# Two-layer graph attention: the identity's load moved ahead of adj's, and the unread products of the first graph laid out anew

## The edit

The load of the identity goes out ahead of the first load of adj. The five products ahead of the f2 turn are gone, sixteen behind it become 17, fourteen behind the last aggregation become 23, and five are new behind the x1 turn. Three ticks of two tables are set otherwise; the order of the steps on TensorE stays as it was.

```diff
--- before.py
+++ after.py
@@ -95,10 +95,10 @@
 FIRST_MASK_BACK = (-160,)
 FIRST_LEAKY = (-155, -153, -153, -153)
 FIRST_BIAS = (-154,)
-FIRST_PROJECT_QK = (-45, -43, -44, -42, -19, -14, -10, -6)
+FIRST_PROJECT_QK = (-47, -45, -46, -44, -19, -14, -10, -6)
 SECOND_LOAD_ADJ = (-230,)
 SECOND_MASK_FRONT = (-228,)
-SECOND_TURN_F2 = (-168,)
+SECOND_TURN_F2 = (-171,)
 LAST_BUT_ONE_TURN_Y = (242, 243)
 LAST_BUT_ONE_STATS_2 = (246, 250)
 LAST_BUT_ONE_APPLY = (283, 284)
@@ -369,10 +369,10 @@
             for tick in TICKS:
                 for g, n in due(AT_LOAD_X, tick, B):
                     load_x(g)
+                if tick == WEIGHTS_IN - 1:
+                    sp.dma_start(ident[:], eye).then_inc(ident_in, 16)
                 for g, n in due(AT_LOAD_ADJ, tick, B, [(1, SECOND_LOAD_ADJ)]):
                     load_adj(g)
-                if tick == WEIGHTS_IN - 1:
-                    sp.dma_start(ident[:], eye).then_inc(ident_in, 16)
                 if tick == WEIGHTS_IN:
                     sp.dma_start(gate_b[:], bg).then_inc(bias_in, 16)
                     load_weights()
@@ -399,7 +399,6 @@
                     mm(ps_t[0][:, 0:P], ident[:], ident[:], start=True, stop=True)
 
             pe.wait_ge(ident_in, 16)
-            keep_going(5)
 
             def split_mm(dst, pairs, start=True, stop=True):
                 for n, (a, c) in enumerate(pairs):
@@ -452,7 +451,7 @@
                                 ident[:])
                 last.then_inc(f2_rows, 1)
                 if g == 0:
-                    keep_going(16)
+                    keep_going(17)
 
             def turn_recip(g, half):
                 pe.wait_ge(rec_wide, 2 * g + half + 1)
@@ -532,7 +531,7 @@
                 if g == 0 and t == 2 and part == 1:
                     last.then_inc(tile_agg, 1)
                 if g == 0 and n == 2 * NT - 1:
-                    keep_going(14)
+                    keep_going(23)
 
             def gate_x(g, n):
                 oh, kt = divmod(n, 2)
@@ -588,6 +587,8 @@
                 for t in range(NT):
                     last = turn(misc[BANK_X1[kt]][:, t * P:t * P + P], hx[:, t, kt * P:kt * P + P], ident[:])
                 last.then_inc(x1_turned, 1)
+                if g == 0 and kt == 1:
+                    keep_going(5)
 
             def project_qk(g, m):
                 n, kt = divmod(m, 2)
```

## The computation

```python
# layer 0
h = x @ W_fc.T;  f1 = h @ a1;  f2 = h @ a2
s = where(adj == 0, -1e9, leaky_relu(f1[:, None] + f2[None, :], 0.2))
x = layernorm(x + elu(softmax(s) @ x))
# layer 1, 8 heads of 32
q, k, v = x @ Wq.T, x @ Wk.T, x @ Wv.T
c = softmax(where(adj != 0, q @ k.T / sqrt(32), -inf)) @ v
g = sigmoid(concat(c, x) @ Wg.T + bg)
out = layernorm(x + g * x + (1 - g) * c)
```

## The kernel as it stood

| what | before |
|---|---|
| median of 3 runs | 973.91 us (973.62 to 974.55) |
| the profiled execution: its own time | 973.1 us |
| the profiled execution: its span | 971.3 us |
| PE busy | 938.6 us (97%) |
| DVE busy | 865.9 us (89%) |
| ACT busy | 788.9 us (81%) |
| POOL busy | 282.5 us (29%) |

### One profiled run, no edit

How to read it: one execution, slowest core, us unless ns; L and a number is a source line. 1 busy time by engine, 2 the same in 40 slices (tenths; PEclk the granted TensorE clock), 3 DMA queues, 4 the chain that set the end, 5 groups by cost and what they waited for, 6 DMA issues and landing times. The chain is left out here.

```text
span 971.3 us, 21582 instructions
## 1 busy us (share of the span) xinstructions
PE 938.6 (97%) x7002; PEld 725.8 (75%) x7002; DVE 865.9 (89%) x2371; ACT 788.9 (81%) x1905; POOL 282.5 (29%) x308
## 2 busy tenths in 40 slices
PE   6799999999999999999999999999999999999996
PEld 5586877778787787877778787777878778787664
DVE  6699899899999989999998999989999998988864
ACT  2288888978888798888879888897888879888783
POOL 2212042232313323241242315223231432322112
PEclk9899999999999999999999999999999999999999
DMA  5172603636244363524536252463624435341511
GB/s 188 45 195 72 168 23 89 174 88 153 61 110 113 88 174 87 133 60 108 137 89 173 64 126 74 99 164 88 157 65 112 103 89 152 88 109 39 127 32 44
DMA packets 64077, 103.48 MB, mean 107 GB/s; under 512 B 9280, under 2 KB 27104, under 8 KB 63968
## 3 DMA queue, kind: packets, MB, share of 16 engines
q1 hardware_dynamic: 63968, 102.11, 42.3%
HBM read 26.58 MB, written 8.39 MB: 36 GB/s over the span
## 5 line engine op out<-in xcount | busy, mean ns | idle before, releaser
L958 ACT ACTIVATE probs<-ps_s,s_min 128x512 f32<-128x512 f32 x512 | 360.7, 704 | 114.2 <-DVE s_min L715 103.4
L715 DVE CUSTOM_DVE_ANT_0 ps_s<-ps_s,mask_add 128x512 f32<-128x512 f32 x512 | 354.3, 695 | 62.0 <-PE ps_s L414 59.9
L425 PE MATMUL ps_t<-ident,probs 128*128 128x128 f32 x2048 | 309.8, 274 | 2.3 <-DVE probs_t L705 0.5
L425 PEld LDWEIGHTS ps_t<-ident,probs 128*128 128x128 f32 x2048 | 247.3, 140 | 84.0 <-issue 36.7
L414 PE MATMUL ps_s<-qk_pack 128*128 128x512 f32 x512 | 254.5, 497 | 4.3 <-ACT probs L958 2.3
L949 ACT COPY probs_t<-ps_t 128x512 f32<-128x512 f32 x368 | 220.1, 598 | 0.3 <-PE ps_t L425 0.3
L414 PEld LDWEIGHTS ps_s<-qk_pack 128*128 128x128 f32 x512 | 96.5, 189 | 50.0 <-ACT probs L958 23.5
L528 PE MATMUL misc<-x_in,z_t 128*128 128x256 f32 x512 | 127.2, 382 | 2.3 <-ACT z_t L978 2.2
L440 PE MATMUL ps_c<-probs_t,v 128*32 128x256 f32 x2048 | 124.2, 382 | 0.0
L1107 POOL TENSOR_TENSOR diff<-x_t,c_t 128x1024 f32<-128x1024 f32 x15 | 35.7, 2382 | 250.2 <-DVE c_t L723 250.2
L958 ACT ACTIVATION_READ_ACCUMULATOR probs<-ps_s,s_min 128x1 f32 x512 | 107.8, 210 | 0.0
(11 more groups left out here) (107 smaller groups left out, 1415.1 us busy)
## 6 DMA issues: line engine op xcount, KB each, us to landing
qk_pack<-stage SPq DMA_DIRECT2D x512, 128.0 KB, 2.8
adj_in<-adj SPq DMA_DIRECT2D x16, 1024.0 KB, 7.2
x_in<-x SPq DMA_DIRECT2D x16, 512.0 KB, 4.0
out<-y_out SPq DMA_DIRECT2D x15, 512.0 KB, 3.2
out<-y_out SPq DMA_DIRECT2D x2, 256.0 KB, 2.3
probs_t<-wq_t SPq DMA_DIRECT2D x1, 256.0 KB, 5.9
probs_t<-wk_t SPq DMA_DIRECT2D x1, 256.0 KB, 6.1
probs_t<-wv_t SPq DMA_DIRECT2D x1, 256.0 KB, 6.2
```

Of the source, the lines that this page charges most:

```text
L425: last = turn(ps_t[u % 2][:, kt * P:kt * P + P], probs[:, u % 2, kt * P:kt * P + P], ident[:])
L715: vec.tensor_tensor_reduce(ps_s[u % 2][:], ps_s[u % 2][:], mask_add[:, g % 2, qt], -SCALE, BIG, ALU.add, ALU.min, s_min[:, u:u + 1]).then_ ...
L958: fun(probs[:, u % 2], ps_s[u % 2][:], ACT.Exp, bias=s_min[:, u:u + 1], scale=-1.0, accum_out=s_sum[:, h, qt:qt + 1]).then_inc(s_exp, 1)
```

## A guess before measuring

The change was taken to act only in the first 40 us, where TensorE has nothing to overlap with. 973.9 - 2.0 - 1.6 + 0.5 = 970.8, taken as 971.0 us since the clock may return only in part; range 969.6 to 973.3.

## On the chip

Change in run time: -0.16%.

| what | before | after |
|---|---|---|
| median, 14 runs each, beside each other | 973.57 us (971.23 to 974.55) | 971.87 us (971.10 to 972.92) |
| ratio of the times, after to before | | 0.9984 (0.9976 to 0.9992) |
| the profiled execution: its own time | 973.1 us | 971.6 us |
| the profiled execution: its span | 971.3 us | 969.8 us |

The kernel became faster by 0.16%, 1.7 us; the forecast was 2.9 us. (Of the tick tables, all four leading entries of `FIRST_PROJECT_QK` and the one of `SECOND_TURN_F2` are set otherwise, five numbers in all; the order on TensorE is as before.)

What follows compares the result with a forecast made beforehand.

Steps and rivals of the forecast that it cites:

- the first projection of q and k: Twelve products from 38.55 us: 4.61 us at mean clock 0.63 would take 2.98 at full clock, bringing 1.6 us back.
- The head: From f2's last column to the first masked z: z would start near 10.85 instead of 12.85, 2.0 us earlier.
- the delay of adj behind the identity's load: At the masks before the first z: adj lands behind 64 KB more, so they end some 0.3 us later.
- The overrun of the 23 products: Ahead of the x1 turn: 46 records end some 0.5 us behind the normalised rows, and the turn queues behind them.
- the interval between the last aggregation and the rows: The stretch holding the 23 products ahead of the x1 turn: it would move 2.0 us earlier but not grow.
- The rival: Clock stays low through 46 records (9.8 us), x1 turn 2.9 us later, projection slow: about 976.8 us; chance of slower 0.06.

## Review

### Why the prediction was right in its direction and too large in its size

The prediction was 971.0 us (969.6 to 973.3), a gain of 2.9 us over 973.9; measured were 971.87 us against 973.57, 1.7 us (ratio 0.9984, 0.9976 to 0.9992). Its sum had three terms.

**The main cause of the gain: the first projection of q and k runs at the full 2.4 GHz clock instead of falling to 1.2 GHz, because 23 unread products, not fourteen, stand ahead of the x1 turn.** The prediction gave this 1.6 us, and that term was right: 4.61 us at a mean granted clock of 0.63 became 3.02 us at 1.00. With the later products alone changed in the old kernel, the time was 971.86 us (ratio 0.9986), all of the gain; with them taken back out of the new kernel it was 973.30 us (1.0001), none of it. Both traces with fourteen products show the projection mostly or wholly at half clock (4.61 and 5.48 us), the four with 23 that were taken of kernels at these times show it at full clock (3.02 or 3.03 us). The five products behind the x1 turn, which the prediction counted together with the 23, do not matter by themselves: without them the kernel took 971.47 us, and the projection still took 3.02 us after 1.42 us idle. One thing is open: seven of 58 executions of the kernel before took 971.03 to 971.51 us, as little as the changed kernel. Perhaps fourteen products keep the clock now and then; no trace of such an execution is on record.

**The head, the way from the last column of f2 to the first masked z, was foreseen as 2.0 us shorter; in the changed kernel's trace it brought 0.28.** This is the step that failed: the delay of adj behind the identity's load was sized too small. The prediction said that the masks would end the wait "some 0.3 us later than now, since adj lands behind 64 KB more". The masks did end the wait, but adj landed 1.9 us later (11.13 instead of 9.23), and the first masked z moved only from 12.85 to 12.57. In two other traces with this order of loads adj landed at 10.66 and 10.69, so that z came 0.7 us earlier than before; in four traces with adj's load first it landed at 8.95 to 9.23. With the identity's load put back behind adj's and the products left as changed, adj landed at 8.95, z started at 10.39, and the kernel took 969.44 us (ratio 0.9963, 0.9949 to 0.9976; 969.66 in another set of runs). By the two ratios the reordered load costs the changed kernel about 2.0 us. The gain of the head was there with the loads in their old order, by taking the five products away from ahead of the f2 turn: z came 2.46 us earlier than before, and the identity, there at 9.17, was in time. The prediction sized the delay as if the transfers went one behind the other. They don't: in the changed kernel the first 256 KB of weights, issued 1.0 us behind adj, landed at 9.97, ahead of adj. The Trainium skill ("DMA: Bandwidth & Descriptors", section on queues, rings and completion order) states that completion is not first in, first out for one issuing engine; the trace agrees, with 9.97 against 11.13.

What makes adj late is the new order together with the weights in flight. With the identity ahead of adj and the weights held until adj was there, adj landed at 8.92; with the weights beside it and its own load first, at 8.95. Where the loads of the new order moved as many bytes from 4 to 9 us as before (349 GB/s against 354), adj still landed at 10.69, so other loads had taken a part of its share. Whether they could because adj's issue came 0.55 us later, or because of the identity's rows ahead of it, was not tried and stays open. The kernel with the weights held took 972.89 us, since VectorE then idled 2.19 us for the second x, and the x1 turn, behind the products, started 1.3 us after its rows were there.

**The overrun of the 23 products, foreseen as 0.5 us lost, did not occur in the changed kernel's profiled execution**: with 23 unread products behind the last aggregation, the next step, the x1 turn, was to stand behind them. They ran at full clock, ended at 35.03, and the rows of x1 came at 35.63. The prediction let the interval between the last aggregation and the rows move without growing. It grew by 1.0 us, from 4.88 (31.09 to 35.97) to 5.90 (29.73 to 35.63), because the last aggregation ran at full clock here, 2.00 us, and at a mean of 0.61 before, 3.17 us. The term is real all the same: with the identity back behind adj, which brought z 2.46 us earlier than before, the turn stood 0.86 us behind its rows (33.94 against 33.08), and without the five products behind the turn it stood 0.34 us behind them (35.95 against 35.61), as the last aggregation had run at half clock. That it was absent here is luck of the clock, and it hid a part of the head's miss in the sum.

**Without the clock, what the head gave was worth nothing.** With the new head but the old later products, the projection began 0.88 us earlier than before and ran at half clock to its end (5.48 us instead of 4.61), so it ended at 43.15, against 43.16 before, and the time was 973.30 against 973.41 us. The Trainium skill ("TensorE: Matmul & The Clock Gate", section on what is actually happening) states that the monitor behind the clock runs freely and is not reset when a kernel starts, so that the point at which the clock changes depends on when the first matmul falls. The traces fit this without proving it: two programs that are the same up to the last aggregation ran it at 1.00 (27.89 to 29.73) and at 0.52 (3.41 us from 27.40).

The rival, a slower kernel at 976.8 us because the clock stays low through all 23 products, did not occur in any run: where the products started at half clock, they took 6.33 us, not 9.8. The 9.8 rested on 0.21 us a record, which is the pace of the first products of the kernel before (26 records in the 5.55 us from 9.45), and not on the pace of this stretch. The measured gain of 0.16% is below 0.2%, and the chance of 0.70 for more was too high for a sum in which two of three terms hung on an unmeasured landing and on the clock.

### What to carry to other kernels

A small load moved ahead of a large one is not priced by its bytes when more loads follow closely: look at which load ends the wait once the small one is there, and try it first in the order. Removing a delay on one engine is worth only what lies between it and the next arrival on the same step; here that was adj, and the load order set it. Where an early chain runs with TensorE mostly idle, the granted clock of the stretch behind it decides as much as the chain's length, so unread work should be sized by trials to hold the clock and to end before the rows it stands ahead of, and each portion should be tried by itself.

### What the runs showed of the hardware that was not expected

- With the same weights issued at about the same time (3.67 against 3.72), adj's 1 MB took 8.5 us from issue to landing (2.65 to 11.13) when issued 1.0 us ahead of them and behind the identity, and 7.1 us (2.10 to 9.23) when issued 1.6 us ahead of them. In two further traces of the first order it took 8.0 us. Without weights beside it, it took 6.3 us (2.64 to 8.92).
- A lower clock can cancel an earlier start: in one trace each, the projection ended at 43.15 when it started at 37.67 and ran at 0.50, and at 43.16 when it started at 38.55 and ran at 0.63.
